# A two-layer attention and feed-forward block on eight cores: how the row maximum is taken from the scores

## What was changed

The diagonal tiles, the matrix of ones, and the two semaphores that announced the tiles are gone. `NM` is stored as bf16 (its values were maxima of bf16 values before). The shift matmul's stationary operand is now one column of `NM`, read with stride zero 128 times, and its moving operand is the negated identity, repeated over the key tiles. One such matmul covers one maximum tile, so a bank takes two matmuls of 256 columns in POS and FULL and four of 128 columns in WINDOW, each with its own weight load, where it took one of 512 columns: 372 matmuls in place of 160 in all.

```diff
-        ones_b = sb("ones_b", [P, P], BF16)
...
-        NM = sb("NM", [P, RING, 4])
-        DG = sb("DG", [P, RING, 4, P], BF16)
+        NM = sb("NM", [P, RING, 4], BF16)
...
             def shift(ev, a, *args):
 
                 r = ring(ev, a, *args)
-                pe.wait_ge(shift_dve, ev.c["shift"])
-                if ev.last("turn", a, *args).c.get("wide", 0):
-                    pe.wait_ge(shift_act, ev.last("turn", a, *args).c["wide"])
+                pe.wait_ge(rowmax_ready, ev.last("turn", a, *args).c["turn"])
+
+                def lower(dst, i, reps):
+
+                    ins = pe.matmul(dst, NM[:, r, i:i + 1].broadcast_to([P, P]),
+                                    negident_b[:, :].unsqueeze(1).broadcast_to([P, reps, P]), start=False, stop=True,
+                                    skip_group_check=True)
+                    return ins
+
                 if a == "a":
...
-                row = DG[:, r, 0:n // P, :].rearrange("p q i -> p (q i)").unsqueeze(1)
                 for half in halves_of(a, *args):
-                    pe.matmul(SB[:, r, BANK * half:BANK * half + BANK], ones_b[:, :], row.broadcast_to([P, BANK // n, n]),
-                              start=False, stop=True, skip_group_check=True).then_inc(scores_shifted, 1)
+                    bank = SB[:, r, BANK * half:BANK * half + BANK].rearrange("p (t n) -> p t n", n=n)
+                    for i in range(n // P):
+                        ins = lower(bank[:, :, P * i:P * i + P], i, BANK // n)
+                    ins.then_inc(scores_shifted, 1)
...
-            def turn(ev, a, *args):
-
-                r, q = ring(ev, a, *args), quarters(a, *args)
-                if q == 1:
-                    return
-                act.wait_ge(rowmax_ready, ev.c["turn"])
-                for i in range((q + 1) // 2, q):
-                    ins = act.activation(DG[:, r, i, :], negident_b[:, :], ACT.Copy, scale=NM[:, r, i:i + 1])
-                ins.then_inc(shift_act, 1)
...
                 dve.tensor_reduce(NM[:, r, 0:q], TB[:, 0:P * q].rearrange("p (q j) -> p q j", q=q), AX.X, ALU.max
                                   ).then_inc(rowmax_ready, 1)
-                dve.wait_ge(rowmax_ready, ev.c["turn"])
-                for i in range((q + 1) // 2):
-                    ins = dve.tensor_scalar(DG[:, r, i, :], negident_b[:, :], NM[:, r, i:i + 1], None, ALU.mult)
-                ins.then_inc(shift_dve, 1)
```

More of the change, by code:

```diff
@@ L313, in pipeline @@
             u = units[k - 1]
-            order.add("turn", *u, counts=("wide",) if quarters(*u) > 1 else ())
+            order.add("turn", *u)
         if tight:
@@ L507, in build @@
         filled, drained = sem("filled"), [sem(f"drained{b}") for b in range(MB_BANK + 1)]
-        scores_ready, colmax_ready, colmax_turned, rowmax_ready, shift_dve, shift_act, scores_shifted = (sem(n) for n in (
-            "scores_ready", "colmax_ready", "colmax_turned", "rowmax_ready", "shift_dve", "shift_act", "scores_shifted"))
+        scores_ready, colmax_ready, colmax_turned, rowmax_ready, scores_shifted = (sem(n) for n in (
+            "scores_ready", "colmax_ready", "colmax_turned", "rowmax_ready", "scores_shifted"))
         root_ready, normed, split, mid_ready, low_ready = (sem(n) for n in ("root_ready", "normed", "split", "mid_ready", "low_ready"))
@@ L676, in prep @@
                     pool.memset(minus_half[:, :], -0.5)
-                    pool.memset(ones_b[:, :], 1.0)
                     pool.memset(zero_col[:, :], 0.0)
@@ L857, in shift @@
                 r = ring(ev, a, *args)
-                pe.wait_ge(shift_dve, ev.c["shift"])
-                if ev.last("turn", a, *args).c.get("wide", 0):
-                    pe.wait_ge(shift_act, ev.last("turn", a, *args).c["wide"])
+                pe.wait_ge(rowmax_ready, ev.last("turn", a, *args).c["turn"])
[4 more added lines that the diff above has]
+                    return ins
                 if a == "a":
                     for n_, (it, c0, n) in enumerate(A_UNITS[args[0]]):
-                        ins = pe.matmul(SB[:, r, P * c0:P * (c0 + n)], ones_b[:, :],
-                                        DG[:, r, n_:n_ + 1, :].broadcast_to([P, n, P]), start=False, stop=True,
-                                        skip_group_check=True)
+                        ins = lower(SB[:, r, P * c0:P * (c0 + n)].rearrange("p (n i) -> p n i", n=n), n_, n)
                     ins.then_inc(scores_shifted, 1)
@@ L1148, in down @@
                 copy_out(ev, MID[0:AR, cols(p)], M(ev)[0:AR, 0:width(p)], ACT.Relu, bias=SEL[0:AR, 0, AR:DOWN])
-            walk({"magnitudes": magnitudes, "tern": tern, "turn": turn, "shift": shift, "prep_fc": prep_fc, "prep_pr": prep_pr,
+            walk({"magnitudes": magnitudes, "tern": tern, "shift": shift, "prep_fc": prep_fc, "prep_pr": prep_pr,
                   "prep_u": prep_u, "a_q": a_q, "a_k": a_k, "proj_q": proj_q, "proj_k": proj_k, "weigh": weigh, "unturn":
```

## The computation

```python
x = L0_attn_a_x                                      # (8, 512, 128)
x = x + _L0_attn_a_ref(_layernorm(x), ...)           # one head, causal
x = x + _L0_ffn_ref(_layernorm(x), ...)
x = x + _L0_attn_b_ref(_layernorm(x), ...)           # 16 heads, relative positions
x = x + _L0_ffn_ref(_layernorm(x), ...)
x = x + _L1_attn_a_ref(_layernorm(x), ...)           # 16 heads, all keys
x = x + _L1_ffn_ref(_layernorm(x), ...)
x = x + _L1_attn_b_ref(_layernorm(x), ...)           # 16 heads, window of 128 keys
x = x + _L1_ffn_ref(_layernorm(x), ...)
...
# in each attention
attn = jax.nn.softmax(scores, axis=-1)               # exp(scores - rowmax) / sum
out = jnp.einsum('bhij,bhjd->bhid', attn, v)
```

## Where the time went without the edit

| | us or share |
|---|---|
| time, median of 3 runs | 437.98 (437.81 to 453.11) |
| span of the profiled execution, slowest core | 435.7 (cores: 432.4 to 435.7) |
| PE busy | 326.5 (75%) |
| PE weight loads busy | 251.8 (58%) |
| DVE busy | 277.5 (64%) |
| ACT busy | 183.8 (42%) |
| POOL busy | 48.6 (11%) |
| chain that ended last | PE 48%, DVE 24%, ACT 10%, issue 8%, DMA 7% |

### Its profile

The page is one execution under the profiler, slowest core; times in us unless marked ns, Lnnn a source line. Parts: engine busy times, 40 slices in busy tenths (PEclk is TensorE's granted clock), DMA queues, the critical chain, the costliest instruction groups (busy, mean ns, idle before and its releaser), DMA issues.

```text
span 435.7 us, 9658 instructions; the slowest of 8 cores (432.4 to 435.7 us)
## 1 busy us (share of the span) xinstructions
PE 326.5 (75%) x3890; PEld 251.8 (58%) x3890; DVE 277.5 (64%) x747; ACT 183.8 (42%) x445; POOL 48.6 (11%) x54
## 2 busy tenths in 40 slices
PE   0739778392899999898772889998685548886875
PEld 0527667371688887675661555565574435554654
DVE  4593455269566556657442899999356628997435
ACT  1422221031445454445211477777563205775560
POOL 4360000019130030000010000000000100000000
PEclk9985996687799999999797899999999586998998
DMA  8600027560040400000202000000000285000000
GB/s 192 218 1 2 0 73 180 128 131 0 2 99 2 98 3 2 2 2 2 64 13 53 21 2 2 4 2 2 2 2 1 72 146 72 2 2 2 2 1 26
DMA packets 19147, 17.66 MB, mean 41 GB/s; under 512 B 1184, under 2 KB 18080, under 8 KB 18464
## 3 DMA queue, kind: packets, MB, share of 16 engines
q1 hardware_dynamic: 19104, 17.05, 16.6%
HBM read 12.59 MB, written 4.46 MB: 39 GB/s over the span
## 4 chain that ended last, share of the span: by engine, by line
PE 48%; DVE 24%; ACT 10%; issue 8%; DMA 7%; POOL 1%; SPq 1%; POOLq 0%; DVEq 0%; ACTq 0%
PE SB L840 8%; PE MB L937 6%; PE SB L872 6%; DVE MX L1233 5%; DVE DG L1245 4%; PE SB L811 3%; PE SB L823 3%; DVE NM L1241 3%; PE TB L740 3%; ACT PT L1083 3%; DVE xn L1289 3%; DMA QH<-q_scratch 2%; ACT sq L1144 2%; DMA QO<-slots_q 2%; ACT DG L1065 2%
## 5 line engine op out<-in xcount | busy, mean ns | idle before, releaser
L1233 DVE TENSOR_REDUCE MX<-SB 128x128 bf16<-128x512 f32 (+3 forms) x122 | 107.9, 896 | 16.6 <-PE SB L811 8.1
L1083 ACT ACTIVATE PT<-SB 128x512 f32<-128x512 f32 x156 | 85.0, 595 | 59.2 <-PE SB L872 59.2
L1065 ACT ACTIVATE DG<-negident_b,NM 128x128 bf16<-128x128 bf16 x97 | 37.4, 401 | 73.1 <-DVE NM L1241 72.1
L872 PE MATMUL SB<-DG,ones_b 128*128 128x512 bf16 x156 | 47.9, 386 | 20.3 <-DVE DG L1245 10.5
L1241 DVE TENSOR_REDUCE NM<-TB 128x2 f32<-128x256 bf16 (+2 forms) x83 | 38.8, 468 | 30.9 <-PE TB L852 30.6
L811 PE MATMUL SB<-QO,KO 128*128 128x128 bf16 x368 | 35.6, 232 | 19.4 <-DMA KO<-slots_k 7.9
L840 PE MATMUL SB<-QH,W 128*128 128x128 f32 x320 | 49.3, 292 | 0.0
L723 POOL TENSOR_TENSOR rs<-var,minus_half 128x2 f32<-128x2 f32 x16 | 11.1, 691 | 288.8 <-DVE nhvar L1271 288.8
L811 PEld LDWEIGHTS SB<-QO,KO 128*128 128x128 bf16 x368 | 24.1, 104 | 32.1 <-issue 18.9
L740 PE MATMUL TB<-ident_b 128*128 128x128 bf16 x550 | 38.4, 234 | 4.8 <-POOL rs L723 4.8
L840 PEld LDWEIGHTS SB<-QH,W 128*128 128x128 f32 x320 | 41.9, 197 | 0.0
(11 more groups left out here) (216 smaller groups left out, 428.4 us busy)
## 6 DMA issues: line engine op xcount, KB each, us to landing
QH<-q_scratch SPq DMA_DIRECT2D x4, 1024.0 KB, 9.1
W<-packed_dram SPq DMA_DIRECT2D x1, 1874.0 KB, 15.3
PT<-packed_dram SPq DMA_DIRECT2D x1, 968.5 KB, 8.3
W<-packed_dram SPq DMA_DIRECT2D x1, 932.0 KB, 10.5
slots_k<-K SPq DMA_DIRECT2D x4, 192.0 KB, 4.9
slots_q<-Q SPq DMA_DIRECT2D x4, 192.0 KB, 3.4
KP<-slots_k SPq DMA_DIRECT2D x4, 192.0 KB
QP<-slots_q SPq DMA_DIRECT2D x4, 192.0 KB
```

The source lines that it names most:

```text
L872: pe.matmul(SB[:, r, BANK * half:BANK * half + BANK], ones_b[:, :], row.broadcast_to([P, BANK // n, n]), start=False, stop=True, skip_grou ...
L1065: ins = act.activation(DG[:, r, i, :], negident_b[:, :], ACT.Copy, scale=NM[:, r, i:i + 1])
L1083: act.activation(probs(a, 2 * it + hg)[:, t, h0:h0 + nh, i0:i0 + ni], slots(a, r)[:, t, :, :], ACT.Exp, scale=8.0 ** -0.5).then_inc(draine ...
L1233: ins = dve.tensor_reduce(dst, src, AX.X, ALU.max)
```

## Timing with the edit

The edit saved 5.8% of the run time.

The changed kernel takes 413.18 us (median of 4 runs, 412.83 to 414.10) against 437.89 us before: ratio 0.9425, 95% interval 0.9407 to 0.9444, so 24.7 us less. The forecast was 422 us with 415 to 429 us. One of the four executions of the kernel before took 453.11 us and was a slow one; the ratio leaves it out.

What follows compares the result with a forecast made beforehand. No single engine bounds the span; the change acts on the path from row maximum to shift. The terms 10 + 4.5 + 1.5 + 1.5 - 1.5 = 16 us less gave 422 us, range 415 to 429 us.

Steps and rivals of the forecast that it cites:

- The stall at the start of POS: Start of POS: a VectorE tile held up by GpSimd's clears while TensorE idles 10.29 us; about 10 us come back.
- The extra matmuls and loads: All stages, mostly POS: 212 more matmuls with weight loads, nearly hidden, charged 1.5 us.
- POS beyond its start: POS after the stall: TensorE is the limit, so most of the 1.5 us matmul charge falls there; no gain listed.
- FULL: Steady chain runs from exponentials to scores and shift without DG; 1.5 us gain, from the stretch where VectorE is last.
- WINDOW: Chain passes through DG on ScalarE or VectorE; sixteen units at 0.3 us give 4 to 5 us.
- The first attention: First attention: three links like those of FULL's chain, 1.5 us gain.
- The way to the other side: Stride-zero loads: each of 372 costs 0.1 us in the open, 21 us net slower, about 459 us; slower had 0.03.

## Looking back

### Why the prediction missed its range: the main cause was right, the sum too small

The change made the kernel 24.7 us faster (437.89 to 413.18 us), in two parts. The largest single cause is that one tile on VectorE no longer stands behind GpSimd's memory clears: with the tiles of the first 8 units of POS moved to ScalarE, and all else as before, the kernel took 426.64 us against 438.50 us, 11.9 us less. The rest comes from the tiles of all other units, which are no longer built or waited for between the row maximum and the shift (the matmuls that subtract the maximum). With these tiles built in the changed kernel at their full length and TensorE waiting for them it took 428.27 us. With a shorter form of them that nobody waits for it took 413.76 us, 14.5 us less.

Of these 14.5 us, 5.7 are TensorE's wait for ScalarE's tile: without that wait alone the kernel took 422.54 us. The other 8.8 us belong to VectorE's tile. Whether they are TensorE's wait for it or the time it takes from VectorE's reductions stays open, as the shorter form took 0.10 us per unit of VectorE's time in POS and FULL and the full one 0.29 us. The two parts measured alone add up to 26.4 us, 1.7 us more than the change brought; the interval of the first is 1.4 us wide to either side.

Point by point. The forecast was 422 us, 16 us less, and the time came out below the range of 415 to 429 us.

- The stall at the start of POS was forecast at 10 us, by TensorE's wait of 10.29 us. The mechanism was right: writing that tile again in the changed kernel, with nobody reading it, cost 9.8 us. The size was low, since the first four units of POS became 12.0 us shorter. The 10.29 us left out what stood around them. After the idle stretch TensorE had a granted clock of 0.50 for 2.6 us, and the next unit took 3.6 us in place of 2.3 us. The prediction also read the tile ahead as undisturbed, at about 0.26 us, but it took 0.94 us (below), which made its unit 0.15 us longer in the median of the cores.
- The page "SBUF — State Buffer" of the Trainium skill, section "Who interferes with whom", says that a VectorE `tensor_scalar` in a two-port mode and a GpSimd instruction exclude each other, and that a `tensor_reduce` and ScalarE are never held. The traces agree with who is held: the tile took 10.96 us on VectorE, while in the same clears a reduction took 1.22 us and two tiles on ScalarE 0.70 us. In which mode the tile ran, no run here shows.
- The extra matmuls and loads were charged with 1.5 us. That term was wrong: the kernel before with its shift cut in the same way took 438.64 us against 438.50 us (ratio 1.0000, 0.9980 to 1.0019). In the units of POS where TensorE is the limit, four matmuls of 256 columns with their loads took 0.44 us and two of 512 columns 0.43 us.
- POS beyond its start was forecast to lose most of that charge, with no gain set against it, as TensorE is the limit there. It gained 2.6 us, and this was the largest miss. Of its 27 units 19 fit that reason and did not change. The other 8 became shorter, and the kernel before had TensorE waiting there for ScalarE's tile (1.7 us in five waits). With the tiles built at full length and both waits these 8 were as long again as before, or longer; the rest of POS took 94.9 us then, with the unread tiles 92.2 us.
- FULL was forecast at 1.5 us, for the stretch where VectorE is last, and gave 3.1 us. Its last 12 units, which are that stretch, gave 1.8 us. The other 1.2 us came from its first 20 units, whose steady chain (exponentials, scores, shift) I read as free of tiles because no piece of it was called a tile. But the shift in that chain took 0.57 us where the same two matmuls took 0.43 us in POS. The missing 0.14 us was the wait for ScalarE's tile, hidden in a piece named after TensorE, in every second unit. A unit went from 1.93 to 1.79 us; with both waits put back it went to 1.93 us again, and with VectorE's wait alone it stayed at 1.79 us.
- WINDOW was forecast at 4 to 5 us and gave 5.6 us. The shorter unread tiles cost 1.2 us of it, VectorE's tile at full length and TensorE's wait for it 2.9 us more, and the wait for ScalarE's tile 1.7 us more. So part of it was the path, as said; how much of it was VectorE's time is open.
- The first attention was forecast at 1.5 us. The start of POS came 0.7 us earlier, and runs that leave this stretch as it was differ by 1.3 us, so no gain is shown there.
- The way to the other side, a stride-zero load that costs 0.1 us in the open, did not happen: the load took 99 ns against 97 ns for a packed one. Its price of 21 us net also counted the loads twice, as it took 37 us against a gain of 16 us from which the 1.5 us for loads had been taken already. The page "TensorE: Matmul & The Clock Gate" of the Trainium skill, section "Weight-path perf modes", allows fast loads for any column step from -1,023 to 1,024 elements, which takes in zero. By that, no difference was to be expected, and the trace shows next to none.

The step that failed is thus the pricing of the stages behind the stall. It took TensorE as the limit of all of POS and put the gain there at nothing, where 8 of 27 units waited for tiles (2.6 us). It read "not named in the chain" in FULL as "nothing to gain" (1.2 us). And it set a cost of 1.5 us against this that did not exist. The stall and WINDOW were right in kind and 2.0 and 1.1 us too small. Taken with the measured sizes (12.0 at the start of POS, 2.6, 3.1 and 5.6 us) the terms give 23.3 us; the stretches ahead of POS, FULL and WINDOW add 0.7, 0.8 and 1.0 us in the median of the cores, and it is not shown what these are. The time follows the slowest core, which gained somewhat less than that median, and fell by 24.7 us.

### What to carry to other kernels

Look for single instructions far above the median of their group: here 1 of 99 took 10.96 us where the median was 0.25 us, and on the page the mean of 390 ns was the sign of it. The kernel before (duration ns, min/median/max):

```profile
L1245 DVE TENSOR_SCALAR DG<-negident_b,NM x99: 247/254/10955, 23.3 to 401.4; 128x128 bf16<-128x128 bf16 x99
```

Where such a VectorE instruction lies beside GpSimd work, try it on ScalarE or do away with it; here either gave back the whole stall.

An operand that only spreads a column over a tile can be the matmul's stationary operand with stride zero, here at the price of an ordinary load (99 ns against 97 ns). TensorE's busy time hardly changed by it (326.5 to 320.1 us); what it saved was the step between the maximum and the shift. To find such a step, compare how long the same matmuls take at the same granted clock where they wait for nothing: 0.57 us against 0.43 us here. The difference is a wait that the chain does not name.

To tell a wait from an engine's time, put the work back at its full length and only then leave out the wait. The unread tiles here were shorter than the ones they stood for, so a stage that did not slow down with them was not yet shown to be free of VectorE's time.

### What the runs showed of the hardware

The hold was longer than any one GpSimd instruction. In the kernel before, the tile started at 99.68 us and ended at 110.64 us. Meanwhile GpSimd ran its last multiplication and seven clears back to back, the longest 3.51 us, and the tile ended 0.05 us behind the last of them, where GpSimd had a semaphore to wait for. Between two multiplications of GpSimd, three microseconds earlier, a tile had got through after 0.94 us:

```profile
96.76 0.94 DVE L1245 TENSOR_SCALAR DG<-negident_b,NM 128x128 bf16<-128x128 bf16 x1
```

The page "SBUF — State Buffer" of the Trainium skill, section "Who interferes with whom", says that the first to issue keeps the shared ports for its whole instruction. Here the loser stayed blocked over a whole run of them. Whether a gap between two clears would let VectorE in wasn't tried.

The start of the program has a second case, alike in both kernels. From the kernel before, VectorE and GpSimd:

```profile
8.43 5.74 DVE L1289 TENSOR_SCALAR xn<-xin,mv,rs 128x128 f32<-128x128 f32 x2
```

```profile
7.88 1.80 POOL L683 MEMSET KP<- 128x2048 f32 x1
9.62 3.51 POOL L683 MEMSET QP<- 128x4096 f32 x1
13.07 0.95 POOL L692 MEMSET VO<- 128x1024 f32 x1
```

The normalisation of two tiles takes 0.60 us elsewhere. This one ended 0.15 us behind GpSimd's last clear, and the chain of the changed kernel has it as a piece of 5.74 us. What it would give to move these clears wasn't run.
